# A decoder layer on one core: attention steps in a new order, two buffers for the reciprocal, and softmax weights turned through DRAM

## Chip, cores and metric

One core of a Trainium2 chip runs the whole program. The metric is the device time of one execution in microseconds (us). TensorE (PE) does the matrix products, VectorE (DVE), ScalarE (ACT) and GpSimd (POOL) the work on vectors; SP and ACT issue the transfers.

## What is computed

The reference is a post-norm decoder layer on 4 sequences of 512 tokens, width 512. It has three parts, each added to its input and normalised: a gated slot attention with 16 heads, a cross attention with the context, and a quantised feed-forward network with Walsh-Hadamard turns. The change lies in the first part, of which this is the core:

```python
z = jax.lax.cumlogsumexp(s, axis=2)
g = jnp.exp(jnp.concatenate([z[:, :, :1], z[:, :, :-1]], axis=2) - z)
p = jnp.exp(s - z)
def step_k(hk, x):
    q_t, k_t, p_t, g_t = x
    hk = hk * g_t[:, :, None, :] + k_t[..., None] * p_t[:, :, None, :]
    return (hk, jnp.einsum('bhk,bhkm->bhm', q_t, hk))
pvT = jax.nn.softmax(okT, axis=-1)
def step_v(hv, x):
    pv_t, v_t, p_t, g_t = x
    hv = hv * g_t[..., None] + p_t[..., None] * v_t[:, :, None, :]
    return (hv, jnp.einsum('bhm,bhmv->bhv', pv_t, hv))
```

## The kernel before

The first part is a loop of 32 steps (STEPS). A step is one pair of heads of one sequence: 128 rows of heads and slots, 512 tokens. The two scans of the reference are turned into matrix products over four blocks of 128 tokens: a causal product inside a block and a state that is carried from block to block. With E = exp(s) and Z its running sum over the tokens, dividing by Z takes the place of the gates, so the reciprocal of Z (the tile ZT) multiplies the scores (OKM) ahead of the softmax, and the softmax weights (WT) behind it.

Each engine walks through the same list of (stage, step), made by `attention_order` from a table of stage names: ALONE for steps 0 to 24, STEP from 25 on, where work of the cross attention stands between the stages (`beside`). Stages in OF_NEXT work for the step after the one whose round it is, and `turn_og`, `turn_o` and `y` for the step before. An engine does its instructions in just this order, and waits in it; each of them waits on counters that the others raise.

The stages of a round, as PE sees them:

- `q`, `k`, `s`, `vg0` to `vg3` are projections, in three passes of high and low parts (`passes`, L482 to L497): 12 matmuls of 128x512 for each of the seven.
- `states` (L561) makes the sums that are carried for the scores, `scores` (L553) the products of queries and keys, `ok` (L575, L580) the scores over the slots, `sums` (L568) the sums carried for the values.
- `turn_ok` (L588) turns the scaled scores on PE so that DVE can take maxima over slots (L1180, L1183); ACT takes the exponential (OKN, L909).
- `turn_w` (L595) turns OKN back with four transposes on PE; DVE multiplies the result out of a bank of PSUM by ZT into WT (L1189). `weights` (L604, L612) multiplies WT with E and with the carried sums, DVE masks the result into AM (L1198), and `values` (L618) multiplies it with V.
- `y` is the output projection of the step before, 24 matmuls.

For steps 2 to 23 (`moved`) some turns are not done on PE: keys (Kt), exponentials (Et) and the gated output (AM, in stage `turn_og`) are stored to DRAM, read back in another order, and turned by DVE in blocks of 32 by 32. Keys and exponentials are sent by SP (L1603 to L1621), the output by ACT (`values_out` L849, `values_in` L854).

PE's results go to eight banks of PSUM. `take` hands out the one due longest, and PE waits there until its last user has read it.

DVE makes ZT for the next step inside stage `vg1`: a running sum (L1137) and a reciprocal (L1140). It may begin only when the multiplication of L1189 has read the old ZT.

Of the kernel before, what the change touches and what calls it, by code (L numbers as in the profile page):

```python
# [60 lines left out]
def turned(n):  # L61
# [5 lines left out]
ALONE = ("states", "q", "k", "tern", "ok", "sums", "load_x", "turn_ok", "s", "turn_og", "vg0", "turn_w", "turn_o",  # L67
        "tern", "vg1", "vg2", "tern", "y", "scores", "weights", "turn_k", "turn_e", "values", "keys", "vg3")
STEP = ("states", "q", "k", "tern", "load_x", "ok", "sums", "turn_o", "s", "turn_ok", "vg0", "turn_w", "tern", "vg1",
        "y", "vg2", "scores", "weights", "values", "keys", "tern", "vg3")  # L70
OF_NEXT = ("q", "k", "s", "vg0", "vg1", "vg2", "vg3", "keys", "scores", "turn_e", "turn_k")
# [45 lines left out]

PLACED = [stage for stage in STEP if stage not in ("scores", "sums", "load_x", "tern")]


def attention_order():

    for stage in OF_NEXT[:9]:
# [11 lines left out]
SEAM = (("states", 31), ("turn_o", 30), ("sums", 31), ("ok", 31), ("y", 30), ("turn_ok", 31), ("unit", 0), ("unit",  # L135
        1), ("turn_w", 31), ("unit", 2), ("weights", 31), ("unit", 3), ("values", 31), ("unit", 4), ("turn_o", 31),
# [3 lines left out]
IN_UNITS = IN_SEAM + len(SEAM)  # L140


def seam_order():

    for p, item in enumerate(SEAM):
        if item and item[0] == "unit":
            yield from ffn_place(item[1])
        elif item:
            yield item
        yield from beside(IN_SEAM + p)  # L150
# [4 lines left out]
    dict(ctx=396, centre=400, n1=406, qk=407, qk_out=409, x101=414, x101_out=415, energy=417, energy_out=418,  # L155
# [70 lines left out]
const_in vec_in raw0_in raw1_in am0_in am1_in og0_in og1_in v_in u_in y_in0 y_in1 y_in2 y_in3 ctx_in xw_in w3_in0 w3_in1 w3_in2 w3_store out_done  # L226
# [1549 lines left out]
```

## Time and profile before

| what | us |
|---|---|
| three timed runs | 1483.97, 1485.65, 1485.66 |
| median | 1485.65 |
| span of the profiled execution (first to last instruction) | 1483.3 |
| PE busy in it | 1448.3 |
| DVE busy | 1091.2 |
| ACT busy | 637.7 |
| POOL busy | 435.9 |

The record gives no whole time of its own for the profiled execution beside the span, and the three runs lie 0.7 to 2.4 us above that span. A timeline row is: start, duration, engine, line, operation, tiles out<-in, shape, how many were merged, and in brackets the idle time before it with what ended it. PE's durations overlap, since matmuls are pipelined, so what one costs is read from start to start.

### The profile page before, as it was taken

The page shows a single profiled execution, that of the slowest core. Times are in us where ns is not written, and L with a number is a line of the kernel's source. Part 1 is how long each engine was busy: PE and PEld are TensorE (multiplying, and loading weights), DVE is VectorE, ACT ScalarE, POOL GpSimd, SP SyncE. Part 2 cuts the span into 40 slices and gives each one's busy share as a digit, 9 for nine tenths or more (in the row PEclk, how much of TensorE's full clock was granted, in tenths as well). Part 3 has the DMA queues.
Part 4 walks back from the last instruction along what each step waited for, and adds up shares of the span by engine and source line. Part 5 has one row for each costly group of instructions (what it writes and reads, how often), then busy time and mean ns, then how long its engine had stood idle before and what let it go on. Part 6 is the DMA issues. An engine that isn't in the chain of part 4 may idle for free.

```text
span 1483.3 us, 23970 instructions
## 1 busy us (share of the span) xinstructions
PE 1448.3 (98%) x9240; PEld 1167.8 (79%) x9240; DVE 1091.2 (74%) x2062; ACT 637.7 (43%) x1205; POOL 435.9 (29%) x283
## 2 busy tenths in 40 slices
PE   8999999999999999999999999999999999999998
PEld 6888888888888888888888888878888646666675
DVE  5567766666667777777677687688787886977788
ACT  4333333333324333333333334234343466776775
POOL 0311011211205445435554423221421343333320
PEclk9999999999999999999999999999999999999999
DMA  4554433443524444435555311101211225444452
GB/s 158 176 138 128 120 97 104 124 119 94 152 71 136 118 139 132 132 110 130 163 157 165 118 44 51 51 8 36 78 44 35 88 79 184 122 129 144 154 172 92
DMA packets 213297, 166.53 MB, mean 112 GB/s; under 512 B 89664, under 2 KB 174528, under 8 KB 213184
## 3 DMA queue, kind: packets, MB, share of 16 engines
q1 hardware_dynamic: 191920, 133.27, 30.4%
q10 hardware_dynamic: 21264, 31.73, 7.2%
q8 instruction: 74, 1.21, 0.3%
q14 instruction: 39, 0.32, 0.1%
HBM read 115.02 MB, written 49.94 MB: 111 GB/s over the span
## 4 chain that ended last, share of the span: by engine, by line
PE 85%; DVE 7%; DMA 2%; POOL 2%; ACT 2%; issue 1%; SPq 0%; POOLq 0%; ACTq 0%; DVEq 0%
PE bank L490 17%; PE bank L496 17%; PE bank L493 17%; PE bank L723 6%; PE bank L618 4%; PE bank L738 4%; PE bank L759 3%; PE bank L580 2%; PE bank L553 2%; PE bank L604 2%; DVE AM L1198 1%; PE bank L575 1%; PE bank L561 1%; PE bank L588 1%; DVE OKM L1176 1%
## 5 line engine op out<-in xcount | busy, mean ns | idle before, releaser
L490 PE MATMUL bank<-Wh,X 128*128 128x512 f32 x512 | 205.6, 402 | 0.1
L496 PE MATMUL bank<-Wh,X 128*128 128x512 f32 x512 | 200.0, 391 | 0.0
L493 PE MATMUL bank<-Wl,X 128*128 128x512 f32 x512 | 199.3, 389 | 0.0
L490 PE MATMUL bank<-X,Wh 128*128 128x512 f32 x384 | 156.4, 407 | 6.3 <-ACT Wh L816 6.3
L1512 POOL TENSOR_TENSOR Wl<-RAW,Wh 128x512 fp32r<-128x512 f32 (+1 forms) x65 | 112.1, 1734 | 135.9 <-ACT Wh L816 135.8
L496 PE MATMUL bank<-X,Wl 128*128 128x512 f32 x384 | 150.8, 393 | 0.0
L493 PE MATMUL bank<-X,Wh 128*128 128x512 f32 x384 | 150.2, 391 | 0.0
L1535 POOL TENSOR_TENSOR sm<-sm,half 128x8 f32<-128x8 f32 x31 | 51.0, 1647 | 328.1 <-DVE sm L1223 328.1
L1558 POOL TENSOR_TENSOR LO<-M,HI 128x512 fp32r<-128x512 f32 x64 | 82.6, 1291 | 160.3 <-PE bank L732 128.0
L878 ACT ACTIVATE V<-bank 128x256 f32<-128x256 f32 x128 | 48.7, 381 | 182.1 <-PE bank L496 181.8
L723 PE MATMUL bank<-XT,W 128*128 128x512 bf16 x512 | 121.9, 381 | 0.6 <-DVE GS L1381 0.6
L1520 POOL TENSOR_SCALAR RAW<-RAW 128x1024 f32<-128x1024 f32 x24 | 88.9, 3704 | 92.4 <-ACT RAW L839 92.4
L496 PEld LDWEIGHTS bank<-Wh,X 128*128 128x128 f32 x512 | 96.1, 188 | 20.9
L493 PEld LDWEIGHTS bank<-Wl,X 128*128 128x128 f32 x512 | 96.4, 188 | 18.0
L490 PEld LDWEIGHTS bank<-Wh,X 128*128 128x128 f32 x512 | 96.3, 188 | 18.0 <-ACT Kt L886 0.4
L916 ACT ACTIVATE OG<-bank 128x512 f32<-128x512 f32 x64 | 38.2, 597 | 166.8 <-PE bank L618 166.8
L1140 DVE RECIPROCAL ZT<-ZT 128x512 f32<-128x512 f32 x32 | 107.3, 3353 | 1.1
L490 PE MATMUL bank<-Woh,OTh 128*128 128x512 f32 x256 | 100.0, 391 | 0.0
L493 PE MATMUL bank<-Wol,OTh 128*128 128x512 f32 x256 | 99.6, 389 | 0.0
L496 PE MATMUL bank<-Woh,OTl 128*128 128x512 f32 x256 | 99.6, 389 | 0.0
L1176 DVE TENSOR_TENSOR OKM<-bank,ZT 128x512 f32<-128x512 f32 x32 | 22.1, 691 | 95.9 <-PE bank L580 95.9
L723 PEld LDWEIGHTS bank<-XT,W 128*128 128x128 bf16 x512 | 48.9, 98 | 53.8 <-issue 5.1
(223 smaller groups left out, 3280.9 us busy)
## 6 DMA issues: line engine op xcount, KB each, us to landing
z_scratch<-EV SPq DMA_DIRECT2D x64, 256.0 KB, 2.0
Z<-z_scratch SPq DMA_DIRECT2D x16, 1024.0 KB, 5.8
o_scratch<-OG ACTq DMA_DIRECT2D x96, 128.0 KB, 2.4
AM<-o_scratch ACTq DMA_DIRECT2D x24, 512.0 KB, 4.7
RAW<-wgT SPq DMA_DIRECT2D x16, 512.0 KB, 4.6
RAW<-wuT SPq DMA_DIRECT2D x16, 512.0 KB, 4.4
RAW<-wdT SPq DMA_DIRECT2D x16, 512.0 KB, 4.4
RAW<-Wo SPq DMA_DIRECT2D x14, 512.0 KB, 4.4
```

What stands on the lines that cost most here:

```text
L490: engine.matmul(o, lh(c), rh(c), start=c == 0, stop=False)
L493: engine.matmul(o, lh(c), rl(c), start=False, stop=False)
L496: last = engine.matmul(o, ll(c), rh(c), start=False, stop=c == n - 1)
L618: mm = engine.matmul(bo[h][:, 128 * i:128 * i + 128], AM[:, h, i, :], V[:, par, i, 128 * h:128 * h + 128], start=False, stop=i == 3)
L723: mm = engine.matmul(bk[:], w[:, c, 128 * j:128 * j + 128], XT[b % 3][:, c, :], start=c == 0, stop=c == 3)
L738: mm = engine.matmul(bh[:, 128 * c:128 * c + 128], Z[:, i % 2, 4 * q + c, :], C[:, 4, :], start=True, stop=True)
L878: engine.activation(V[:, par, i, :], bk[:, 0:256], ACT.Copy).then_inc(S["v_evac"], 1)
L1140: engine.reciprocal(ZT[:], ZT[:]).then_inc(S["z_recip"], 1)
L1512: engine.tensor_tensor(lo, r, hi, ALU.subtract).then_inc(S["w_lo_g"], 1)
L1520: engine.tensor_scalar(r, r, MAGIC - 1.0, MAGIC + 1.0, ALU.max, ALU.min).then_inc(S["w3_clip"], 1)
L1535: engine.tensor_tensor(smv[:, 4, :], smv[:, 3, :], half[:, 0:8], ALU.pow).then_inc(S["o_rstd"], 1)
L1558: engine.tensor_tensor(LO[:, n % 2, :], M[n % 3], HI[:, n % 3, :], ALU.subtract).then_inc(S["h_lo"], 1)
```

## The change

1. ALONE and STEP are written anew. In ALONE, `s` stands between `sums` and `turn_ok`; `q` follows `turn_ok`; `states`, for the next step, stands with `scores` and `weights` near the end; the running sum and the reciprocal are stages of their own (`scan`, `recip`), ahead of `vg0`. `weights` is cut in two (`carried` is its second half), and `mask`, `gates`, `new_vg`, `new_wo` are stages of their own.
2. ZT gets a twin, ZT1; steps take turns. The running sum no longer waits for this step's WT.
3. For steps 2 to 23 the four transposes of `turn_w` are gone from PE. ACT stores OKN to DRAM (`w_out`), and reads it back in blocks with four transfers (`w_in`); DVE turns it in place and multiplies it by the reciprocal (`w_done`).
4. The four counters of the loads of Y become one, and some places of the cross attention move.

```diff
-ALONE = ("states", "q", "k", "tern", "ok", "sums", "load_x", "turn_ok", "s", "turn_og", "vg0", "turn_w", "turn_o",
-        "tern", "vg1", "vg2", "tern", "y", "scores", "weights", "turn_k", "turn_e", "values", "keys", "vg3")
+ALONE = ("k", "tern", "ok", "gates", "sums", "load_x", "s", "turn_ok", "scan", "recip", "w_out", "q", "vg0",
+        "turn_w", "turn_og", "vg1", "turn_o", "turn_k", "w_in", "tern", "turn_e", "w_done", "vg2", "keys", "vg3", "tern", "y",
+        "states", "scores", "weights", "new_vg", "carried", "mask", "values", "new_wo")
...
+        ZT1 = sb("ZT1", [128, 512], F, G)
+        way_w = nc.dram_tensor("weights_scratch", (128, 512), F).ap()
+        ZTS = (ZT1[:], ZT[:])
...
-                elif stage == "turn_w":
+                elif stage == "turn_w" and not moved(n):
                     bw = take(("w", n), (S["w_evac"], n + 1))
...
+                if stage == "s" and 2 <= n < MOVED + 2:
+                    values_out(n - 2)
+                if stage == "scan" and 2 <= n < MOVED + 2:
+                    values_in(n - 2)
...
+                elif stage == "w_out" and moved(n):
+                    act.wait_ge(S["ok_exp"], n + 1)
+                    act.wait_ge(S["w_in"], 64 * (n - 2))
+                    engine.dma_start(way_w, OKN[:]).then_inc(S["w_stored"], 16)
+                elif stage == "w_in" and moved(n):
+                    act.wait_ge(S["w_stored"], 16 * (n - 1))
+                    act.wait_ge(S["ov_sum"], 2 * n)
+                    src = way_w.rearrange("(a r) (i b c) -> r i a b c", a=4, i=4, b=4)
+                    for b in range(4):
+                        engine.dma_start(WT[32 * b:32 * b + 32].rearrange("p (i a c) -> p i a c", i=4, a=4),
+                                         src[:, :, :, b]).then_inc(S["w_in"], 16)
...
+                elif stage == "scan":
+                    dve.wait_ge(S["e_exp"], n + 1)
+                    dve.wait_ge(S["w_evac"], n - 1)
...
+                elif stage == "recip":
+                    dve.wait_ge(S["z_scan"], n + 1)
+                    engine.reciprocal(ZTS[par], ZTS[par]).then_inc(S["z_recip"], 1)
...
+                elif stage == "w_done" and moved(n):
+                    dve.wait_ge(S["w_in"], 64 * (n - 1))
+                    engine.transpose(WT[:], WT[:]).then_inc(S["w_turned"], 1)
+                    dve.wait_ge(S["w_turned"], n + 1)
+                    engine.tensor_tensor(WT[:], WT[:], ZTS[par], ALU.mult).then_inc(S["w_evac"], 1)
```

**PE, from the scores to their turn.** Before, a turned product of OKM follows the carried sums at once (L580 is `ok`, L568 `sums`, L588 `turn_ok`, L490 the first pass of `s`):

```order
L580 MATMUL bank<-AM,Et 64x128 x7
L568 MATMUL bank<-V,Et 64x128 [waits v_evac,hk_evac]
L568 MATMUL bank<-V,Et 64x128 x5
L588 MATMUL bank<-C,OKM 128x128 [waits ok_norm]
L588 MATMUL bank<-C,OKM 128x128 x3
L490 MATMUL bank<-X,Wh 128x512 [waits w_lo_g,u_made]
```

Now the first pass of `s` (L506) follows the sums (L584), and the turn (L604) comes behind the twelfth matmul of `s`, the row of L512 here:

```order
L596 MATMUL bank<-AM,Et 64x128 x7
L584 MATMUL bank<-V,Et 64x128 x6
L506 MATMUL bank<-X,Wh 128x512 [waits w_lo_g]
L509 MATMUL bank<-X,Wh 128x512
L512 MATMUL bank<-X,Wl 128x512
...
L604 MATMUL bank<-C,OKM 128x128 [waits ok_norm]
L604 MATMUL bank<-C,OKM 128x128 x3
```

The wait for OKM (`ok_norm`) has moved from behind 6 short products to behind those and 12 long ones.

**ACT, from the exponential to the third value block.** Before (L909 the exponential, L878 and L880 the two reads of a value bank, L923 the output's high part):

```order
L854 DMA AM<-o_scratch 128x1024 [waits ok_sum,o_stored]
L909 ACTIVATE OKN<-OKN 128x512 [waits ok_less_max]
L872 ACTIVATE ET<-ET 128x512 [waits s_clip]
L878 ACTIVATE V<-bank 128x256 [waits proj_vg]
L880 ACTIVATE U<-bank 128x256
L923 ACTIVATE OTh<-AM 128x512 [waits ot_made]
L923 ACTIVATE OTh<-AM 128x512
```

Now (L928 the exponential, L932 `w_out`, L953 the high part, L938 `w_in`):

```order
L928 ACTIVATE OKN<-OKN 128x512 [waits ok_less_max]
L873 DMA AM<-o_scratch 128x1024 [waits ok_sum,o_stored]
L932 DMA weights_scratch<-OKN 128x512 [waits w_in,ok_exp]
L884 ACTIVATE QP<-bank 128x512 [waits proj_q]
...
L953 ACTIVATE OTh<-AM 128x512 [waits ot_made]
L953 ACTIVATE OTh<-AM 128x512
L938 DMA WT<-weights_scratch 32x16x32 [waits w_stored]
L938 DMA WT<-weights_scratch 32x16x32 x3
```

ACT's queue has gained a store and four loads, and the loads stand behind the output's high part, which waits for DVE's turn of AM (`ot_made`).

**DVE, from the reciprocal to the second mask.** Now, with what stands around `w_done` (L1227, L1229; L1139 turns AM, L1173 reads value banks, L1293 adds `y`, L1193 adds the states, L1233 masks):

```order
L1168 RECIPROCAL ZT<-ZT 128x512 [waits z_scan]
...
L1139 STREAM_TRANSPOSE AM<-AM 128x1024 [waits ot_in]
L1280 TENSOR_TENSOR OTl<-AM,OTh 128x512 [waits o_hi] x2
L1143 STREAM_TRANSPOSE Kt<-Kt 128x384 [waits kt_in]
L1148 STREAM_TRANSPOSE Et<-Et 128x512 [waits hk_mm,et_in]
L1227 STREAM_TRANSPOSE WT<-WT 128x512 [waits w_in]
L1229 TENSOR_TENSOR WT<-WT,ZT 128x512 [waits w_turned]
L1173 SCALAR_TENSOR_TENSOR U<-U,bank 128x256 [waits g_tanh] x2
L1293 TENSOR_TENSOR Y<-Y,bank 128x512 [waits y_add,y_mm]
L1193 TENSOR_TENSOR HK<-bank,HK 64x64 [waits hk_add,hk_evac]
L1233 TENSOR_TENSOR AM<-bank,C 128x512 [waits weights] x2
```

The transfers of WT end in a wait (`w_in`) on DVE, and behind it queue the last two value banks, the four additions of `y`, the states and the mask that `values` on PE waits for.

## Rows read from the trace of the kernel before

**Rows 1.** The page, parts 1 and 2: busy time of engines, granted clock of PE.
```profile
PE 1448.3 (98%) x9240; PEld 1167.8 (79%) x9240; DVE 1091.2 (74%) x2062; ACT 637.7 (43%) x1205; POOL 435.9 (29%) x283
...
PEclk9999999999999999999999999999999999999999
```
**Rows 2.** Timeline of PE, 253 to 290 us: one round, from `scores` to `scores`.
```profile
252.87 1.16 PE L553 MATMUL bank<-QP,KT 64*128 64x128 f32 x16
254.76 0.84 PE L612 MATMUL bank<-HV,WT 64*128 64x128 f32 x12
...
286.56 1.16 PE L553 MATMUL bank<-QP,KT 64*128 64x128 f32 x16
```
**Rows 3.** The same view, around `turn_w`.
```profile
274.90 0.40 PE L496 MATMUL bank<-Wh,X 128*128 128x512 f32 x1
275.13 0.60 PE L595 MATMUL bank<-C,OKN 128*128 128x128 f32 x4
275.49 0.48 PE L490 MATMUL bank<-Wh,X 128*128 128x512 f32 x1
275.81 0.39 PE L493 MATMUL bank<-Wl,X 128*128 128x512 f32 x1
```
**Rows 4.** Waits of PE over the span: who for whom, us, times, longest.
```profile
PE bank L588 <- DVE OKM L1176: 0.9, 4, 0.2
```
**Rows 5.** Timeline of PE, 253 to 290 us: from `sums` to `turn_ok`.
```profile
268.19 0.82 PE L568 MATMUL bank<-V,Et 128*64 128x128 f32 x12
269.15 0.66 PE L588 MATMUL bank<-C,OKM 128*128 128x128 f32 x4
```
**Rows 6.** Timeline of PE, 876 to 880 us: `sums` with another product behind it.
```profile
877.32 0.83 PE L568 MATMUL bank<-V,Et 128*64 128x128 f32 x12
878.07 1.09 PE L628 MATMUL bank<-C,OG 128*128 128x128 f32 x8
```
**Rows 7.** Timeline of DVE, 300 to 334 us.
```profile
303.59 0.68 DVE L1180 TENSOR_REDUCE sm<-bank 128x8 f32<-128x512 f32 x1
...
307.55 1.25 DVE L1109 STREAM_TRANSPOSE AM<-AM 128x1024 f32<-128x1024 f32 x1 [0.57 <-DMA AM<-o_scratch]
...
310.04 0.69 DVE L1189 TENSOR_TENSOR WT<-bank,ZT 128x512 f32<-128x512 f32 x1
...
312.64 1.22 DVE L1137 TENSOR_TENSOR_SCAN ZT<-C,ET 128x512 f32<-128x512 f32 x1
...
317.16 0.69 DVE L1142 SCALAR_TENSOR_TENSOR U<-U,bank 128x256 f32<-128x256 f32 x2
317.76 1.94 DVE L1257 TENSOR_TENSOR Y<-Y,bank 128x512 f32<-128x512 f32 x3
...
322.36 1.29 DVE L1198 TENSOR_TENSOR AM<-bank,C 128x512 f32<-128x512 f32 x2 [0.62 <-PE bank L604]
...
324.05 0.67 DVE L1118 STREAM_TRANSPOSE Et<-Et 128x512 f32<-128x512 f32 x1
...
331.40 0.94 DVE L1165 TENSOR_TENSOR HK<-bank,HK 64x64 f32<-64x64 f32 x4
```
**Rows 8.** Timeline of SP, 300 to 334 us: four loads of the same form.
```profile
310.81 2.60 SPq L1621 DMA_DIRECT2D Et<-e_scratch  x4
```
**Rows 9.** Timeline of ACT, 300 to 334 us (ACTq: transfers that it issues).
```profile
309.55 1.16 ACT L923 ACTIVATE OTh<-AM 128x512 fp32r<-128x512 f32 x2
...
331.44 1.78 ACTq L849 DMA_DIRECT2D o_scratch<-OG  x4
```
**Rows 10.** Source view of L854 (AM<-o_scratch on ACT's queue, 512 KB, 24 of them).
```profile
DMA to landing us min/median/max: 3.1/4.7/6.6
```
**Rows 11.** Transfers by line: count, KB each, median us to landing.
```profile
e_scratch<-ET SPq DMA_DIRECT2D x22, 256.0 KB, 3.9
```
**Rows 12.** Source view of L1621 (Et<-e_scratch, 64 KB each, 88 of them).
```profile
DMA to landing us min/median/max: 2.2/2.6/4.3
```
**Rows 13.** Timeline of POOL, 420 to 520 us: one piece of the ternary weights.
```profile
487.52 3.62 POOL L1520 TENSOR_SCALAR RAW<-RAW 128x1024 f32<-128x1024 f32 x1 [1.79 <-ACT RAW L839]
```

More of the change, by code:

```diff
@@ L63, in turned @@
     return sum(not moved(m) for m in range(n))
[L67 to L71 removed]
+ALONE = ("k", "tern", "ok", "gates", "sums", "load_x", "s", "turn_ok", "scan", "recip", "w_out", "q", "vg0",
+        "turn_w", "turn_og", "vg1", "turn_o", "turn_k", "w_in", "tern", "turn_e", "w_done", "vg2", "keys", "vg3", "tern", "y",
+        "states", "scores", "weights", "new_vg", "carried", "mask", "values", "new_wo")
+STEP = ("gates", "states", "q", "k", "tern", "load_x", "ok", "sums", "turn_o", "s", "turn_ok", "vg0", "turn_w", "tern", "scan", "recip", "vg1",
+        "y", "new_wo", "vg2", "scores", "weights", "carried", "values", "mask", "gates_now", "keys", "tern",
+        "vg3", "new_vg")
+BEFORE = ("q", "k", "s", "vg0", "vg1", "vg2", "vg3", "keys", "scan", "states", "scores", "mask", "recip")
+OF_NEXT = ("q", "k", "s", "vg0", "scan", "recip", "vg1", "vg2", "vg3", "keys", "scores", "turn_e", "turn_k", "new_vg", "mask")
 def step_order(n, tasks):
@@ L114, in raw_tasks @@
     yield STEPS - 1, ("WO", LOADS - 1)
-PLACED = [stage for stage in STEP if stage not in ("scores", "sums", "load_x", "tern")]
+PLACED = [stage for stage in STEP if stage not in ("scores", "sums", "gates", "gates_now", "mask", "scan", "recip", "w_out", "w_in", "w_done", "new_vg", "new_wo", "carried", "load_x", "tern")]
 def attention_order():
-    for stage in OF_NEXT[:9]:
+    for stage in BEFORE:
         yield stage, 0
@@ L132, in attention_order @@
                 place += 1
-SEAM = (("states", 31), ("turn_o", 30), ("sums", 31), ("ok", 31), ("y", 30), ("turn_ok", 31), ("unit", 0), ("unit",
-        1), ("turn_w", 31), ("unit", 2), ("weights", 31), ("unit", 3), ("values", 31), ("unit", 4), ("turn_o", 31),
+        for place in range(place, len(PLACED) * (n + 1)):
+            yield from beside(place)
+SEAM = (("states", 31), ("turn_o", 30), ("sums", 31), ("ok", 31), ("y", 30), ("new_wo", 30), ("turn_ok", 31), ("unit", 0), ("unit",
+        1), ("turn_w", 31), ("unit", 2), ("weights", 31), ("carried", 31), ("unit", 3), ("values", 31), ("unit", 4), ("turn_o", 31),
         ("unit", 5), ("y", 31))
@@ L606, in attend @@
                                 mm.then_inc(S["weights"], 1)
+                elif stage == "carried":
+                    bo = [bank("o", n, h) for h in range(2)]
                     pe.wait_ge(S["hv_add"], 3 * n + 3)
@@ L1155, in attend @@
                 smv = sm[:, par]
[L1156 to L1159 removed]
+                if stage == "states":
                     bh = bank("hk", n)
@@ L1458, in attention @@
             def attention(stage, n):
-                if stage in ("q", "k", "s", "vg0", "vg1", "vg2", "vg3"):
+                if stage in ("q", "k", "s", "scan", "recip", "vg0", "vg1", "vg2", "vg3"):
                     project(stage, n)
```

71 lines of the change are left out of this document (36 added, 35 removed).

## The prediction

> **What bounds the kernel now.** I read the page first: PE is busy for 98% of the span at the full clock of 2.4 GHz, DVE for 74% [rows 1]. So a round of the attention lasts as long as PE's own list of work, and a change gains what it takes off that list or out of its gaps, unless another engine, in its fixed order, comes to be late. The timeline of PE then gives the length of a round: from one `scores` to the next, 286.56 - 252.87 = 33.69 us [rows 2]. Within it a matmul of 128x512 follows the one before at 0.23 us, as 274.90 to 275.13 shows [rows 3]; this pitch prices everything below. The view of waits is of little use here: it holds DVE's OKM to account for 0.9 us in the whole span [rows 4], though the gap ahead of `turn_ok` comes in every round, because the modelled ends of pipelined matmuls cover it.
>
> **The transposes that go.** In `turn_w` four transposes start at 275.13, the next projection at 275.49, its second pass at 275.81 [rows 3]. Without them the second pass would come one pitch after 275.13, at 275.36. So a round loses 0.36 us of transposes and 0.09 us of change-over: 0.45 us. There are 22 such rounds (steps 2 to 23): **-9.9 us**. All of it lies on PE's path.
>
> **The gap ahead of turn_ok.** `sums` starts at 268.19 and `turn_ok` at 269.15, 0.96 us later [rows 5]; where another product follows, the same `sums` takes 878.07 - 877.32 = 0.75 us [rows 6]. The 0.21 us are the wait for OKM. With `s` in between, 12 x 0.23 = 2.8 us of PE work covers OKM's multiplication, of the size of 0.69 us [rows 7], so the wait goes in the 25 rounds that use ALONE: **-5.2 us**. If that cover were gone, 0.21 us per round would be back. `turn_ok` now stands alone between long matmuls, which costs one change-over (0.09 us), and `states` joins `scores`, which saves one: nil.
>
> **The gap ahead of values** stays: `carried` follows `weights` as its second half did, and the masks still come between.
>
> **What DVE and ACT get.** DVE's multiplication into WT (0.69 us [rows 7]) stays in kind; added is a turn in place of WT, of the shape of Et's, 0.67 us. At 74% [rows 1], some 25 us of a round of 33.7, DVE has room by amount; the question is order. Nor does ACT lack time (43% [rows 1]), but its queue gains a store and four loads, the loads with 2.60 us of issue, by the same form on SP [rows 8]. SP keeps its list; its loads of new weights move within a round and are not late, since each has at least one projection ahead of its use.
>
> **The chain that decides.** I follow it from the end of `turn_ok` on PE to the second mask, for which PE waits before `values`. PE's cover, to the end of `weights`: `q` 2.8, four value blocks 11.0, `y` 24 x 0.23 = 5.5, `states` 0.6 (six short products at the 0.09 of a transpose), `scores` and first half of `weights` 254.76 - 252.87 = 1.9 [rows 2]: 21.8 us. The chain, durations from [rows 7 to 9] but for the landings:
>
> - DVE: maximum and difference, 2 x 0.69 = 1.4; running sum and reciprocal, 317.16 - 312.64 = 4.5; one value bank, a reduction and a small product, 0.4 + 0.7 + 0.2 = 1.3. Total 7.2. The running sum needs exp(s) from ACT, which is ready by then.
> - AM's turn, 1.25. Its data are stored by ACT behind the gates (1.78 of issue) and read back in 4.7 at the median [rows 10]. By the same counting that is about 0.5 after DVE is ready: 0.5.
> - ACT's high part of the output 1.16; then `w_in` may issue. Its store was made 6 us earlier, against 3.9 to land [rows 11]. The last of the four loads goes out 3 x 0.65 = 1.95 later and lands in 2.6, as Et's do [rows 12].
> - DVE: turn and multiplication 1.4, two value banks 0.7, four additions of `y` 2.6, states 0.94.
>
> Sum 7.2 + 0.5 + 1.25 + 1.16 + 1.95 + 2.6 + 1.4 + 0.7 + 2.6 + 0.94 = 20.3 us, and half a microsecond for a dozen hand-overs: 20.8 against 21.8. So the chain has about **1.0 us to spare**, and in a round without trouble WT costs nothing. The landing is the unknown. Its bounds are 2.2 (least of Et's) and 6.6 us (most of AM's, on ACT's own queue); I take 2.6, the median of the form that is nearest in size and shape. Up to 3.6 us it is hidden; beyond, each further microsecond is a microsecond of PE.
>
> **What is lost again.** Where three pieces of the ternary weights fall into a round, the last one's store on ACT waits for POOL to finish the piece before it, 3.6 us and more [rows 13]; that piece now starts behind `w_in`, so ACT reaches the copy of the states late. That is some 6 rounds at 0.3 us, and landings above 3.6 us in perhaps a fifth of the rounds at 0.3: **+3 us**. At the start `states` of step 0 no longer has `scores` ahead of it: +0.6 as an estimate, within the 0.95 us that `scores` takes there (half of the 1.9 above). Steps 25 to 31, the seam and the feed-forward part keep their order, so their gaps stay; bound +-2.
>
> Sum: -9.9 - 5.2 + 3 + 0.6 = -11.5; with the tail open on both sides I put it at **-12**. The span was 1483.3, so 1471.3 in that execution. The runs' median is 1485.65, 2.35 above that span, and a difference carries over: **1473.6 us**.
>
> **Rivals.**
>
> *The new wait takes the place of the old one.* If loads of WT land like AM's, 4.7 us [rows 10], they are 1.1 us past what is covered, and every one of the 22 rounds has PE waiting at `values` behind DVE's four additions and two masks: 22 x 1.1 = 24 against 15 gained, so +9: 1495. It decides from a landing of 3.6 us, and cancels the gain at 4.3, which is the most that Et's ever took [rows 12]. For it: DRAM and the 16 engines get 22 stores and 88 loads more, and the loads sit on ACT's queue behind 512 KB of AM. Against it: 88 loads of just this form have a median of 2.6, with the other traffic running. The Trainium skill speaks for this rival: the page "VectorE: DVE Perf Modes", section "Rules for kernel authors", advises TensorE for a 128x128 transpose if PSUM may hold the result, and its section "The three transpose paths" calls a plain strided DMA copy a trap. By that rule the edit goes the wrong way; the rows say that a transpose on PE costs 0.09 us of the one engine that is full, and the DMA's microseconds cost nothing while they are covered.
>
> *Half the gain goes back through ACT.* ACT's fixed order now holds `w_in` and its wait ahead of the reads of `vg2` and `vg3`, so banks come free late and PE waits for one at `states` or `weights`. For 22 rounds at 0.3 us that gives 6.6 us back on top: 1480. For it: the margin of 1.0 us is thin. Against: the banks of `vg2` are wanted at `scores`, several microseconds later.
>
> *Only the transposes count.* If the wait for OKM turns up again elsewhere (DVE now gates the output before it, so OKM or the maximum may come late), the gain is 9.9 less the 3.6 lost: 1479.
>
> *More than forecast.* With no loss at all and the rounds with new output weights freed of DVE's scaling ahead of the mask, -16: 1469.6.
>
> **How the numbers follow.** A measurement of this kernel tells about 0.2%, 3 us, from no change. Forecast (1469 to 1477) 0.55; more than that 0.08; only the transposes 0.12; half given back 0.12; the new wait 0.13. All but the last lie below 1482.7, but the edges of the two weak cases and the light end of the wait (landings near 4.0) reach past it: faster 0.82, same 0.08, slower 0.10. The range leaves out the heavier half of the new wait and the far edge of the best case: 1467 to 1484.
>
> **What would show it.** Right: no L595-like transposes between `vg0` and `vg1` in rounds of steps 2 to 23; `sums` followed by the next product after 0.75 us; rounds of 33.0 us instead of 33.69; WT's loads landing in under 3.6 us; DVE done with the states' additions before `weights` ends on PE. Wrong: a gap over 0.95 us ahead of `values`, with DVE's additions of `y` bunched up behind a wait for WT; or PE waiting at `scores` or `weights` for a value bank or a `y` bank. A saving of more than 17 us would mean that I missed a gap; rounds longer than 33.7 that the loads are the new bound.

## The result and the profile after

The changed kernel took **1512.04 us** (median of 4 runs, 1510.16 to 1515.83); the kernel before, on the same chip, 1485.66 (4 runs, 1483.97 to 1487.04). The ratio is 1.0182, with a 95% interval of 1.0168 to 1.0197: slower by 26 us, where 12 us less were forecast. Here and below a time is the median of the executions of a kernel in the chip's faster state; single slow ones are left out. The profiled execution of the changed kernel is the longest of its four: its span is 1514.0 us, 30.7 more than before's 1483.3.

The page of the changed kernel, against [rows 1] (busy times; transfers of ACT's queue, q10; the chain that ended last, by engine):

```profile
PE 1451.0 (96%) x9118; PEld 1171.2 (77%) x9152; DVE 1104.3 (73%) x2084; ACT 635.1 (42%) x1205; POOL 442.4 (29%) x283
...
q10 hardware_dynamic: 70896, 43.27, 10.6%
...
PE 63%; DMA 12%; DVE 12%; ACT 4%; POOL 3%; ACTq 3%; issue 3%; SPq 1%; POOLq 0%; DVEq 0%
```

The same two lines of the kernel before:

```profile
q10 hardware_dynamic: 21264, 31.73, 7.2%
...
PE 85%; DVE 7%; DMA 2%; POOL 2%; ACT 2%; issue 1%; SPq 0%; POOLq 0%; ACTq 0%; DVEq 0%
```

The engines are busy for nearly the same time (DVE for 13 us more); ACT's queue carries 49,632 more packets, and PE, which was 85% of the chain, is 63% of it. DMA and DVE have come in: some of the work that PE's list covered is covered no more.

Timeline of PE after, one round without trouble, against [rows 2, 3, 5]:

```profile
223.97 1.16 PE L569 MATMUL bank<-QP,KT 64*128 64x128 f32 x16
...
233.15 0.83 PE L584 MATMUL bank<-V,Et 128*64 128x128 f32 x12
233.90 0.50 PE L506 MATMUL bank<-X,Wh 128*128 128x512 f32 x1
...
236.80 0.60 PE L604 MATMUL bank<-C,OKM 128*128 128x128 f32 x4
237.15 0.48 PE L506 MATMUL bank<-X,Wh 128*128 128x512 f32 x1
237.47 0.40 PE L509 MATMUL bank<-X,Wh 128*128 128x512 f32 x1
...
257.09 1.16 PE L569 MATMUL bank<-QP,KT 64*128 64x128 f32 x16
```

From `scores` to `scores` it is 33.12 us, `sums` is followed after 0.75, and no transposes of OKN stand in it: the forecast round of 33.0, almost. But only 6 of the 22 rounds with the trip (from `scores` of step 2 to `scores` of step 24) are like that; the other 16 take 33.4 to 40.4. The two ends of that stretch:

```profile
89.99 1.16 PE L569 MATMUL bank<-QP,KT 64*128 64x128 f32 x16
855.57 1.16 PE L569 MATMUL bank<-QP,KT 64*128 64x128 f32 x16
```

and in the kernel before:

```profile
84.37 1.16 PE L553 MATMUL bank<-QP,KT 64*128 64x128 f32 x16
826.69 1.16 PE L553 MATMUL bank<-QP,KT 64*128 64x128 f32 x16
```

By these marks the 30.7 us lie in three places: the start 5.6 (89.99 - 84.37), the 22 rounds 23.3 (765.6 against 742.3), everything after 1.8. But the marks do not stand at the same work in the two kernels. In the new order the last value block (`vg3`) and `states` of a step stand ahead of its `scores`, in the old order behind:

```profile
89.23 0.83 PE L577 MATMUL bank<-Et,Kt 128*128 128x128 f32 x6
```

That is 12 x 0.23 = 2.8 and 89.99 - 89.23 = 0.8, some 3.5 us of PE's work that has only moved from behind the marks to ahead of them. Without it the start costs about 2 us, the 22 rounds 23.3 (both of their marks move alike), and what comes after them about 5.3. PE's waits after, us in all, times, longest, against [rows 4]:

```profile
PE bank L637 <- DVE AM L1233: 14.1, 12, 2.7
...
PE bank L506 <- DVE OTl L1280: 6.3, 6, 1.6
PE bank L621 <- DVE Y L1293: 5.8, 7, 1.1
PE bank L506 <- ACT Kt L907: 3.2, 1, 3.2
```

The second mask (AM), the output's low part (OTl), the sums of `y` and a late Kt are what PE waits for, besides the first weights (Wh), for which both kernels wait alike.

**How a round goes wrong, first form.** The timelines of the changed kernel around 495 us, ACT first:

```profile
487.24 2.02 ACTq L938 DMA_DIRECT2D WT<-weights_scratch  x3
...
489.99 1.25 ACT L858 ACTIVATE RAW<-RAW,half,ws 128x1024 f32<-128x1024 f32 x1 [2.21 <-issue]
...
496.54 1.24 ACT L858 ACTIVATE RAW<-RAW,half,ws 128x1024 f32<-128x1024 f32 x1 [4.21 <-POOL BW L1559]
497.69 0.43 ACT L920 ACTIVATE HK<-bank 64x64 f32<-64x64 f32 x2
```

POOL, which makes the piece ternary:

```profile
491.32 3.62 POOL L1556 TENSOR_SCALAR RAW<-RAW 128x1024 f32<-128x1024 f32 x1 [13.74 <-ACT RAW L858]
495.02 1.04 POOL L1559 TENSOR_SCALAR BW<-RAW 128x1024 bf16<-128x1024 f32 x1
```

DVE, the states and the second mask:

```profile
498.15 0.95 DVE L1193 TENSOR_TENSOR HK<-bank,HK 64x64 f32<-64x64 f32 x4 [2.19 <-ACT HK L920]
499.13 1.29 DVE L1233 TENSOR_TENSOR AM<-bank,C 128x512 f32<-128x512 f32 x2
```

PE, the values:

```profile
499.88 3.38 PE L637 MATMUL bank<-V,AM 128*128 128x128 f32 x16 [2.18 <-DVE AM L1233]
```

ACT issues WT's loads, and only then rounds a ternary piece (L858), after 2.21 us in which it did nothing but issue; POOL gets it at 491.32 and needs 4.7 us; the next piece on ACT waits for that, in front of the copy of the states (L920); DVE adds the states late and masks late, and PE stands for 2.2 us. Then PE pays again. Two stretches in the view of windows (columns: the stretch, its length, busy us of PE, PEld, DVE, ACT and POOL, PEclk as a share of 2.4 GHz, DMA share, GB/s):

```profile
497.00:500.00 3.00, 0.82 (x15) 0.62 (x12) 1.76 (x6) 1.10 (x3) 2.14 (x1) 1.00 0.52 175
500.40:503.80 3.40, 3.40 (x16) 3.30 (x15) 0.46 (x2) 1.11 (x2) 2.12 (x2) 0.51 0.04 8
```

After a stall of 2.2 us, 3.4 us run at 1.2 GHz instead of 2.4, and cost 1.7 more. The 22 rounds have four such stretches: behind the waits of 2.18, 2.21 and 2.17 us for the mask, in steps 14, 17 and 22, and behind the 3.24 for Kt in step 23. Behind the waits of up to 1.6 us the clock stayed at 2.4.

**Second form.** ACT around 205 us:

```profile
201.54 2.79 ACTq L868 DMA_DIRECT2D o_scratch<-OG  x4
...
210.01 0.34 ACTq L873 DMA_DIRECT2D AM<-o_scratch  x1
```

SP at the same time:

```profile
201.48 0.33 SPq L1730 DMA_DIRECT2D RAW<-wuT  x1
...
202.32 0.45 SPq L1730 DMA_DIRECT2D RAW<-wuT  x1
```

The gated output is stored while two loads of 512 KB start; its read (L873), which has to wait for that store, goes out 8.5 us after the store's first issue (4.2 in the clean round above, 236.22 to 240.38). AM, OTl, `w_in` behind them, WT and the sums of `y` are all late: that round took 34.66 us. Steps 5 and 9 are the only ones where two loads of 512 KB start within 1.2 us of the store's first issue, and they have the longest delays, 8.5 us both. This part belongs to the order and not to W's trip: without the trip (e1 below) the reads of these two steps go out 8.45 and 8.21 us after the store, and the rounds still take 34.23 and 34.86.

### The profile page after: what moved, and what is told of

Same layout as the page of the kernel before. It is cut to its first block, busy times and chain, and to the rows that moved or that the text cites. A ratio compares the mean times of both kernels' runs of the same rounds, so it can differ in the third digit from the quotient of the medians.

```text
span 1514.0 us, 23969 instructions
## 1 busy us (share of the span) xinstructions
PE 1451.0 (96%) x9118; PEld 1171.2 (77%) x9152; DVE 1104.3 (73%) x2084; ACT 635.1 (42%) x1205; POOL 442.4 (29%) x283
## 4 chain that ended last, share of the span: by engine, by line
PE 63%; DMA 12%; DVE 12%; ACT 4%; POOL 3%; ACTq 3%; issue 3%; SPq 1%; POOLq 0%; DVEq 0%
PE bank L506 11%; PE bank L512 11%; PE bank L509 11%; PE bank L742 6%; PE bank L637 4%; DMA AM<-o_scratch 4%; PE bank L757 4%; DMA o_scratch<-OG 3%; PE bank L778 3%; PE bank L596 2%; DVE OG L1269 2%; DMA e_scratch<-ET 2%; POOL RAW L1556 1%; ACTq L868 1%; DVE AM L1233 1%
## 5 line engine op out<-in xcount | busy, mean ns | idle before, releaser
L506 PE MATMUL bank<-Wh,X 128*128 128x512 f32 x512 | 201.3, 393 | 0.1
L512 PE MATMUL bank<-Wh,X 128*128 128x512 f32 x512 | 199.5, 390 | 0.0
L506 PE MATMUL bank<-X,Wh 128*128 128x512 f32 x384 | 161.3, 420 | 6.4 <-ACT Wh L835 6.4
L1548 POOL TENSOR_TENSOR Wl<-RAW,Wh 128x512 fp32r<-128x512 f32 (+1 forms) x65 | 115.7, 1787 | 164.0 <-ACT Wh L835 164.0
L1571 POOL TENSOR_TENSOR sm<-sm,half 128x8 f32<-128x8 f32 x31 | 54.8, 1769 | 357.2 <-DVE sm L1258 357.2
L509 PE MATMUL bank<-X,Wh 128*128 128x512 f32 x384 | 152.2, 396 | 0.0
L512 PE MATMUL bank<-X,Wl 128*128 128x512 f32 x384 | 151.9, 396 | 0.0
L742 PE MATMUL bank<-XT,W 128*128 128x512 bf16 x492 | 117.6, 379 | 1.8 <-DVE GS L1417 0.6
L512 PEld LDWEIGHTS bank<-Wh,X 128*128 128x128 f32 x512 | 96.1, 188 | 20.4
L506 PEld LDWEIGHTS bank<-Wh,X 128*128 128x128 f32 x512 | 96.1, 188 | 19.6 <-ACT Kt L907 0.4
L506 PE MATMUL bank<-Woh,OTh 128*128 128x512 f32 x256 | 101.6, 397 | 9.7 <-DVE OTl L1280 6.3
L512 PE MATMUL bank<-Woh,OTl 128*128 128x512 f32 x256 | 100.3, 392 | 0.0
L1293 DVE TENSOR_TENSOR Y<-Y,bank 128x512 f32<-128x512 f32 x128 | 81.7, 681 | 18.3 <-PE bank L512 18.2
L506 PEld LDWEIGHTS bank<-X,Wh 128*128 128x128 f32 x384 | 73.6, 192 | 23.7 <-ACT Wh L835 6.4
```

Of the source, the lines that this page charges most:

```text
L506: engine.matmul(o, lh(c), rh(c), start=c == 0, stop=False)
L509: engine.matmul(o, lh(c), rl(c), start=False, stop=False)
L512: last = engine.matmul(o, ll(c), rh(c), start=False, stop=c == n - 1)
L742: mm = engine.matmul(bk[:], w[:, c, 128 * j:128 * j + 128], XT[b % 3][:, c, :], start=c == 0, stop=c == 3)
L1293: engine.tensor_tensor(yo, yo, bank("y", n, i)[:], ALU.add).then_inc(S["y_add"], 1)
L1548: engine.tensor_tensor(lo, r, hi, ALU.subtract).then_inc(S["w_lo_g"], 1)
```

## The experiments

Theories: **T1**, a ternary piece stands on ACT ahead of the copy of HK; **T2**, the trips of other tiles (the output above all) land late; **T3**, the DRAM turn of W: **T3a** the time of the engine that issues it, **T3b** WT's own landing, **T3c** its traffic; **T4**, the order by itself; **T5**, formed on the way, below. All kernels do the whole computation, some with idle work on top. Ratios are to the kernel before on the same chip.

| run | time, us | ratio (95%) | `scores` of step 2 at | 22 rounds | rest |
|---|---|---|---|---|---|
| before | 1485.66 | | 84.37 | 742.3 | 656.6 |
| after | 1512.04 | 1.0168 to 1.0197 | 89.99 | 765.6 | 658.4 |
| e1_order_only | 1491.94 | 1.0025 to 1.0054 | 89.58 | 747.5 | 655.3 |
| e5_turn_only | 1501.96 | 1.0087 to 1.0118 | 85.05 | 759.2 | 656.0 |
| e2_tern_late | 1500.04 | 1.0057 to 1.0118 | 89.62 | 754.5 | 658.5 |
| e4_weights_on_sp | 1502.86 | 1.0099 to 1.0129 | 90.09 | 753.1 | 656.7 |
| e6_both | 1502.53 | 1.0092 to 1.0126 | 89.02 | 750.8 | 656.3 |
| e7_weights_first | 1499.04 | 1.0079 to 1.0109 | 89.17 | 752.6 | 656.1 |
| e8_order_tern_late | 1491.84 | 1.0029 to 1.0057 | 89.09 | 746.1 | 655.2 |
| e9_idle_trip | 1500.94 | 1.0090 to 1.0120 | 84.88 | 759.1 | 657.1 |
| e10_idle_on_sp | 1501.63 | 1.0094 to 1.0133 | 84.64 | 759.4 | 655.0 |
| e12_idle_act | 1496.39 | 1.0058 to 1.0090 | 84.33 | 754.4 | 657.1 |
| e11_turn_on_sp | 1511.53 | 1.0164 to 1.0201 | 85.40 | 765.4 | 657.8 |
| e16_before_wo_late | 1519.42 | 1.0206 to 1.0241 | 84.86 | 769.1 | 663.6 |
| e13_idle_wo_late | 1520.17 | 1.0215 to 1.0249 | 84.81 | 769.0 | 663.3 |
| e15_turn_wo_late | 1517.06 | 1.0187 to 1.0221 | 84.88 | 762.9 | 668.0 |
| e14_loads_on_sp_wo_late | 1516.78 | 1.0191 to 1.0221 | 85.73 | 765.7 | 664.1 |
| e18_idle_wo_mask | 1489.70 | 1.0017 to 1.0036 | 84.86 | 746.5 | 655.6 |
| e17_turn_wo_mask | 1487.46 | 1.0001 to 1.0024 | 84.99 | 741.9 | 658.9 |
| e20_ten_steps | 1493.49 | 1.0026 to 1.0054 | 85.04 | 749.3 | 657.8 |

The last three columns are of the profiled execution, read like the two pairs of `scores` rows above; a profiled execution can lie some us off the median (e1 2.3 and e2 4.4 above it, e6 4.6 below). In the kernels with the new order (after, e1, e2, e4, e6, e7, e8) the first of them holds the 3.5 us that have moved, and the last lacks them.

### The two halves apart

**e1_order_only**: everything but the DRAM turn. `moved_w` stands in place of `moved` at W's store, loads, turn and transposes:

```diff
+def moved_w(n):
+    return False
```

> The new order and the second reciprocal buffer alone; the softmax weights of all steps are turned on TensorE as before. It keeps the new order's late pieces (a ternary piece on ScalarE ahead of the copy of HK, the gate product's trip with its reading issue behind a wait) and drops the DRAM turn of W. T3 (the DRAM turn of W and its traffic are what costs): the order alone keeps its gain of 5.2 us ahead of turn_ok, so about 1480 us, within 1476 to 1484. T1/T2/T4 (the order puts other work too late: the ternary pieces ahead of the copy of HK, about 2.2 us and some half clock in each of 6 rounds; the trip of the gate product): the loss stays, and the 9.9 us of transposes come back on top, so 1510 to 1524 us.

**e5_turn_only**: the old tables, with the second ZT and the DRAM turn put in:

```diff
-"turn_ok", "s", "turn_og", "vg0", "turn_w", "turn_o",
-        "tern", "vg1", "vg2", "tern", "y",
+"turn_ok", "s", "w_out", "turn_og", "vg0", "turn_w", "turn_o",
+        "w_in", "tern", "vg1", "vg2", "tern", "w_done", "y",
```

> The old order, with the second reciprocal buffer and with W of steps 2 to 23 turned through DRAM and VectorE (store issued behind S, loads behind turn_o, turn and product ahead of y). T3 (the DRAM turn costs whatever the order): no better than before, 1486 to 1510 us, with waits of VectorE for WT and later landings of AM, Et and Kt in the trace. T1/T2/T4 (the new order is at fault): the 22 transposes groups go, 0.45 us each, so 1476 us, within 1472 to 1482.

Neither is as any theory had it. The order alone costs 6 us, the turn alone 16, both 26: both halves lose, the turn in either order. Their clean rounds are shorter than before's: 33.57 in e1, 33.22 in e5, against 33.69 before and 33.12 with both. The loss lies in single rounds; e5's is 16.9 in the rounds, where 22 x 0.46 = 10 should have been gained. The order's, in its profiled execution, is about 1.7 at the start (5.2 less the moved 3.5), 5.2 in the 22 rounds and about 2 behind them. Its largest single loss is the last of the rounds, 38.1 us. There PE turns the keys of step 24, the first that do not go through DRAM, and ACT copies them (Kt) behind a ternary piece, so that PE waits, with a stretch at 1.2 GHz behind it; ACT and PE in e1:

```profile
824.20 1.23 ACT L862 ACTIVATE RAW<-RAW,half,ws 128x1024 f32<-128x1024 f32 x1
```

```profile
826.39 0.50 PE L510 MATMUL bank<-Wh,X 128*128 128x512 f32 x1 [1.87 <-ACT Kt L911]
```

With the trip the same wait is the 3.2 us for Kt in the list above, and the round takes 40.4.

### In the changed kernel: the piece, and who issues

**e2_tern_late** moves the third piece of a step behind `states`; **e4_weights_on_sp** moves W's five issues to SP; **e6_both** does both; **e7_weights_first** puts W's loads ahead of Et's on SP and DVE besides.

```diff
-"vg2", "keys", "vg3", "tern", "y", "states", "scores"
+"vg2", "keys", "vg3", "y", "states", "tern", "scores"
...
+sends += [(place, sent, n - (sent[0] == "w")) for sent in ("e_out", "w_out", "k_in", "e_in", "w_in")
```

> The changed kernel, with the third ternary piece of a step moved from ahead of y to behind states, on all engines. T1 (the pieces that block ScalarE ahead of the copy of HK, in the six rounds of steps 12, 13, 15, 16, 17 and 21, are the loss): TensorE's waits for the second mask (14.1 us in 12) drop below 5 us, the stretches at half clock behind them go, so 1512 minus 9 to 18: 1494 to 1503 us. T2/T3 (the trips through DRAM): those rounds keep most of their excess, 1506 to 1513 us. If the piece is only late elsewhere then (its own results are wanted at the end of the round): above 1512.

> The changed kernel, with the store and the four loads of W issued on SyncE's queue instead of ScalarE's (order there: store of E, store of W, load of Kt, loads of Et, loads of W). T3a (what costs is ScalarE's time: 3.0 us of issues a round, which block the pieces behind them): every round gets that time back on ScalarE, 1497 to 1505 us. T3b/T2 (what costs is the transfers' landing, not who issues them): 1508 to 1516 us. If SyncE's wait for the store of W holds back Kt and Et: slower, 1516 to 1530 us, with waits of TensorE for Kt and Et.

> The changed kernel with both moves at once: the third ternary piece behind states (alone 1500.0 us, 12 less than the change) and the store and loads of W issued by SyncE (alone 1502.9 us, 9 less). If ScalarE's queue is late from two causes that add (T1 the piece ahead of the copy of HK, T3a the 3.0 us of issues): 1491 us, within 1487 to 1496. If both moves relieve the same wait: 1499 to 1502 us.

> The kernel with both moves, and in addition W's loads ahead of Et's in SyncE's queue, with W's turn and product ahead of Et's turn on VectorE. With W's issues on SyncE the trace showed TensorE waiting for the last sum of y 10.6 us in 12 rounds, and VectorE idle for WT up to 3.1 us ahead of those sums. T3b (WT lands too late for the sums of y): 5 to 9 us below the kernel with both moves, 1480 to 1488 us. Rival (the transfers share what they have, Et is late instead and states wait): within 2 us of the kernel with both moves.

T1 holds for about 12 of the 26 us (the five executions of e2 spread from 1490.6 to 1504.4): PE's wait for the second mask falls from 14.1 us to this, of which 3.9 stand behind step 25 in e1 too:

```profile
PE bank L637 <- DVE AM L1233: 4.5, 6, 2.7
```

T3a holds for 9. But the two do not add: e6 is no better than e2. In its place stands another wait, in PE's waits of e4:

```profile
PE bank L621 <- DVE Y L1282: 10.6, 12, 1.1
```

In e6 it is 8.5 us in 9 rounds, and OTl costs 4.1. In e4 and e6 DVE waits for WT ahead of the sums of `y`, so these end after PE's last pass of `y`. e7 brings WT earlier, and the wait shrinks, but OTl's grows (PE's waits of e7):

```profile
PE bank L506 <- DVE OTl L1269: 6.5, 7, 2.4
...
PE bank L621 <- DVE Y L1282: 5.2, 11, 0.6
```

T3b is so far right that WT is late; 3.5 us came of it instead of 5 to 9, and the intervals of e6 and e7 meet. What is left in e7 above e1 is 7 us, and the 10 of the transposes that should have come on top.

**e8_order_tern_late** is e1 with e2's move:

> The new order with W turned on TensorE (1491.9 us), and the third ternary piece behind states. T1 (the piece ahead of the copy of HK is the order's own loss too): 1485 to 1489 us. T2 (the order's loss is the start, the gate product's trip and the Kt of step 24): 1490 to 1494 us.

1491.84 against 1491.94: without the trip, the third piece has room where it stood. In these rounds T1 is no property of the order alone but of the order and the trip's issues together.

### What the trip costs when nobody uses it

**e9_idle_trip**: the kernel before, plus W's trip into a spare tile; PE still turns W. **e10_idle_on_sp**: the same trip issued by SP. **e12_idle_act**: no trip, but five copies on ACT of about that length.

```diff
+                elif stage == "w_in" and moved(n):
+                    act.wait_ge(S["w_stored"], n - 1)
+                    for b in range(4):
...
+                        engine.activation(WT2[:], OKN[:], ACT.Copy).then_inc(S["w_in"], 1)
```

> The kernel before, with all of W's traffic added and nothing that uses it: in steps 2 to 23 ScalarE stores the exponentials and loads them back transposed by blocks into a spare tile, at the places of the kernel that has the DRAM turn in the old order, while W is still turned on TensorE. T3a (issues on ScalarE and traffic cost, whoever waits for W): most of the 26 us by which that kernel missed its 1476 us comes on top of the kernel before, 1500 to 1512 us. T3b (only the wait for WT and VectorE's extra work cost): 1484 to 1489 us.

> The kernel before with W's idle trip (stored and loaded into a spare tile that nobody reads, W still turned on TensorE), now issued by SyncE, in the order store of W, store of E, loads of W, loads of Kt, loads of Et. The same trip issued by ScalarE cost 16 us, all of it in three rounds in which the issues stood ahead of a ternary piece. T3a (ScalarE's time): nearly all of it goes, 1484 to 1488 us. T3c (the traffic itself slows the loads of RAW): 1494 to 1501 us stay.

> The kernel before with no trip of W at all, and in its place as much time of ScalarE: at the store's place one copy of 128 columns (about 0.3 us), at the loads' place four copies of 512 columns (about 0.6 us each, 2.5 us) into a spare tile, with W turned on TensorE. T3a (ScalarE's time is what costs): the 16 us of the idle trip come back, 1495 to 1502 us. T3c (the traffic): 1484 to 1488 us.

The idle trip costs 16 us whoever issues it (16.2 and 16.7 against before on the same chips), and plain work on an ACT that was 43% busy costs 11: its busy time grows from 637.7 us to 693.3, 2.5 a round. In e9 all of it is in three rounds, of steps 13, 17 and 22, with 37.2, 41.7 and 39.8 us; the others take 33.7 to 33.9. In e12 it is the same three, with 36.5, 38.0 and 39.3, and in each of them PE waits 2.8 us for the second mask. The timelines of e9 around the mask of the last of the three, ACT first:

```profile
761.76 2.65 ACTq L921 DMA_DIRECT2D WT<-weights_scratch  x4
...
765.13 1.25 ACT L841 ACTIVATE RAW<-RAW,half,ws 128x1024 f32<-128x1024 f32 x1 [4.13 <-issue]
```

SP:

```profile
771.23 0.37 SPq L1701 DMA_DIRECT2D RAW<-Wo  x1
```

POOL, on the piece whose buffer that load takes:

```profile
770.16 1.04 POOL L1537 TENSOR_SCALAR BW<-RAW 128x1024 bf16<-128x1024 f32 x1
```

DVE, the scaling of Wo and the mask:

```profile
775.80 1.37 DVE L1098 TENSOR_SCALAR RAW<-RAW,gwc 128x1024 f32<-128x1024 f32 x1 [4.48 <-DMA RAW<-Wo]
777.09 1.27 DVE L1212 TENSOR_TENSOR AM<-bank,C 128x512 f32<-128x512 f32 x2
```

PE, `scores` and `values`:

```profile
770.53 1.16 PE L555 MATMUL bank<-QP,KT 64*128 64x128 f32 x16
777.82 3.11 PE L620 MATMUL bank<-V,AM 128*128 128x128 f32 x16 [4.56 <-DVE AM L1212]
```

The same place of the kernel before, on SP (`scores` starts there at 759.02):

```profile
755.73 0.63 SPq L1687 DMA_DIRECT2D RAW<-Wo  x1
```

and on DVE:

```profile
760.74 0.75 DVE L1085 TENSOR_SCALAR RAW<-RAW,gwc 128x1024 f32<-128x1024 f32 x1 [0.88 <-DMA RAW<-Wo]
761.41 1.28 DVE L1198 TENSOR_TENSOR AM<-bank,C 128x512 f32<-128x512 f32 x2
```

There is the chain (**T5**): a ternary piece on ACT behind W's loads, POOL's 4.7 us on it, its buffer free, SP's load of the new set's Wo into that buffer, DVE's scaling of Wo, and behind that, in DVE's order, the second mask. Before, the piece is on ACT 9.7 us ahead of `scores` (at 749.37), Wo's load is issued 3.3 us ahead of it, and DVE waits 0.88; in e9 the piece comes 5.4 us ahead, the load 0.7 us behind `scores`, 4 us later, DVE waits 4.48, and PE 4.56 with a stretch at 1.2 GHz behind it. With SP as the issuer, SP's own list makes Wo late, 3.2 us behind `scores`, though POOL was done with the buffer at 765.9; SP's queue in e10, where W's, Kt's and Et's loads stand in front:

```profile
763.96 2.60 SPq L1623 DMA_DIRECT2D WT<-weights_scratch  x4
...
772.01 0.63 SPq L1702 DMA_DIRECT2D RAW<-Wo  x1
```

The Trainium skill says, on its page "DMA: Bandwidth & Descriptors", section "Issuing engines are not separate DMA queues", that transfers issued from SP and ACT run on the same 16 engines and interleave, and that spreading them saves only the sequencer's issue time. e9 and e10 agree in their totals; e12, which has no transfer, shows that time on ACT alone brings 11 of the 16 us. Whether the other 5 are longer issues or the traffic, no run parts.

**e11_turn_on_sp** is e5 with the trip on SP, W's loads ahead of Kt's and Et's:

> The old order with W turned through DRAM and VectorE, and the trip issued by SyncE, W's loads ahead of those of Kt and Et (in the old order Kt and Et are turned after the weights). Issued by ScalarE this kernel took 1502.0 us; its clean rounds were 33.22 us, 0.46 less than before's 33.69. T3a: with ScalarE's 3.0 us back all rounds are clean, 1485.7 minus 22 x 0.46: 1475.6 us, within 1473 to 1480. T3b (WT lands too late even so): 1482 to 1492 us, with waits for WT ahead of y. T3c (traffic): above 1490 us.

A miss: 10 us worse than e5. PE waits 17.4 us in 17 for the sums of `y`: W's loads wait in SP's list behind loads of RAW and for W's store (55 us in 20), and WT comes later than from ACT (DVE waits 16.0 us for it in 11 rounds, against 2.2 in 5 in e5). The chain to the mask is still there too (11.5 us in 5).

### Taking the chain away

**e16_before_wo_late** (control), **e13_idle_wo_late**, **e15_turn_wo_late** and **e14_loads_on_sp_wo_late** are the kernel before, e9, e5 and e5 with W's loads on SP, with the new Wo taken behind `values`:

```diff
-"turn_k", "turn_e", "values", "keys", "vg3")
+"turn_k", "turn_e", "values", "new_wo", "keys", "vg3")
```

> Control: the kernel before with only the new set's Wo moved behind the values. In the kernel before the chain is just covered (VectorE waits 1.1 us for Wo's load in all), so nothing is to be won: 1484.5 to 1486.5 us. If the move itself costs (the pair of V and G weights behind it is late), above 1488 us.

> The kernel before with W's idle trip on ScalarE (1500.9 us), and the new set's Wo taken out of its load buffer behind the values instead of behind y on all engines, so that VectorE's wait for its load no longer stands ahead of the second mask. T5 (the chain third ternary piece, buffer, load of Wo, VectorE, mask is what every extra microsecond on ScalarE or SyncE breaks): the three rounds of 37.2, 41.7 and 39.8 us become 33.7 to 34.5, and the time 1485 to 1488 us. T3c (traffic or ScalarE's time at large): 1495 to 1502 us.

> The old order with W turned through DRAM, issued by ScalarE (1502.0 us), with Wo behind the values. T5: the two rounds of about 41 us go, 7.5 us each, 1485 to 1489 us; the rest above 1475.6 us is then the trip itself (W's wait ahead of the sums of y, rounds of 34.4 to 35.2 us in steps 11 to 15). T3c: no better than 1498 us.

> As the kernel before this one in the list, but W's four loads issued by SyncE ahead of those of Kt and Et; W's store stays on ScalarE right behind its exponential. Meant to beat both kernels: ScalarE keeps only 0.4 us of the 3.0. If ScalarE's lateness is what is left: 1475 to 1480 us. If W's landing is (SyncE holds RAW loads in front of W's loads): 1485 to 1495 us.

The place was badly chosen: the move costs 34 us by itself. Wo keeps its buffer longer, the second half of the V and G weights is loaded late, and ACT has its copy in front of HK's: in the control's round of step 21 ACT waits 4.7 us for that load, and DVE 6.6 for ACT's copy of HK.

Still the pair answers the question: against its control the idle trip now costs 0.8 us instead of 16.2, and the turn in use gains 2.4; with W's loads on SP besides (e14) it gains no more. Since HK's waits might hide something, two more runs put Wo only behind the second mask, **e18_idle_wo_mask** (e9) and **e17_turn_wo_mask** (e5):

```diff
-"tern", "y", "scores", "weights", "turn_k"
+"tern", "y", "scores", "weights", "new_wo", "turn_k"
```

> The kernel before with W's idle trip on ScalarE (1500.9 us), and the new set's Wo one place later: behind the weights' stage, so that VectorE does the second mask first and then waits for Wo's load. T5 (the chain to that mask): 1485 to 1489 us, and no wait of TensorE over 1 us for the second mask in steps 13, 17 and 22. T3c (traffic or ScalarE's time at large): 1497 to 1502 us.

> The old order with W turned through DRAM by ScalarE's queue (1502.0 us), and the new set's Wo behind the second mask. T5: the two rounds of about 41 us and the half clock behind them go, and what the transposes gave is seen: 1478 to 1484 us, faster than both kernels. If the wait only moves to the values, the states or HK: 1488 to 1500 us.

The idle trip: 16 us become 4. The turn: 1501.96 becomes 1487.46, which makes up 14.5 us and is 0.1% above before. DVE in e18 masks first and waits afterwards, where only the turns of Kt and Et stand next behind it, and PE goes on:

```profile
764.86 1.29 DVE L1215 TENSOR_TENSOR AM<-bank,C 128x512 f32<-128x512 f32 x2 [1.29 <-PE bank L609]
766.91 1.38 DVE L1101 TENSOR_SCALAR RAW<-RAW,gwc 128x1024 f32<-128x1024 f32 x1 [0.76 <-DMA RAW<-Wo]
```

PE waits no more for the second mask in these 22 rounds. T5 is shown for the old order. No run has Wo in this place without the trip; but in the kernel before, the three rounds are together only 0.8 us longer than the others, so the move alone has little to win. For the changed kernel T5 says nothing: there Wo is taken behind the values. e17 is no gain all the same: 9 of its 22 rounds are above 33.5, mostly with PE at the sums of `y` (4.5 us in 7) or a late HK or Et.

**e20_ten_steps**: e5 with the trip in ten steps only, picked by e5's short rounds.

```diff
+BY_DRAM = (2, 3, 4, 5, 6, 9, 10, 16, 18, 19)
```

> The kernel before (order and Wo as they were) with W turned through DRAM and VectorE in ten steps only, 2 to 6, 9, 10, 16, 18 and 19, whose rounds took 33.2 us in the trace of the old order with the trip in all steps; TensorE turns W in the others. If the price of the transposes holds and the loss belongs to the rounds with late pieces: ten times 0.46 us less, 1481 us, within 1480 to 1483, faster than both kernels. If the trip costs in the rounds that follow too: 1484 to 1490 us.

A miss; the steps were picked wrongly: `values` of a step stand behind the next `scores`, so the trip of step 16 gains in its own round and is paid for in the round of step 17, which was left out for its own 40.9 us in e5. That round took 41.6 us. DVE there:

```profile
594.87 1.33 DVE L1110 TENSOR_SCALAR RAW<-RAW,gwc 128x1024 f32<-128x1024 f32 x1 [4.18 <-DMA RAW<-Wo]
```

No version beat the kernel before.

## Why the prediction was wrong, point by point

- **Transposes that go, -9.9.** Right: clean rounds lost 0.45 us from e1 to after (33.57, 33.12) and 0.47 from before to e5 (33.69, 33.22).
- **Gap ahead of turn_ok, -5.2.** Half right: `sums` is followed after 0.75 us as forecast, yet a clean round of e1 is only 0.12 us shorter than before's. The change-over of the `turn_ok` that now stands alone costs 0.09 (237.15 to 237.47 is 0.32, where 0.23 is the pitch), and nothing was saved at `states` to pay for it. So about -2.6 in 22 rounds.
- **Start, +0.6.** Mis-sized, by less than the 5.6 us between the marks: 3.5 of them are work that has moved. Of the other 2, PE stands 1.2 us in front of `states` of step 0 (the four transposes ahead of it start at 28.60 and take 0.36), which waits for Et, and the first projections run at a pitch of 0.43 us instead of 0.23 until 12.1 us, before until 9.4:

```profile
30.15 0.91 PE L577 MATMUL bank<-Et,Kt 128*128 128x128 f32 x6 [0.95 <-ACT Et L912]
```

- **"Nor does ACT lack time (43%)", and SP's loads "are not late".** The first is the step that failed. Room by amount says nothing of the places where a queue's next entry is already due. In the changed kernel, taking the five issues off ACT gave back 9 us (e4), and taking the ternary piece from ahead of the copy of the states 12 (e2); in the old order 2.5 us of ACT's time in each round cost 11 us, at 46% busy (e12). That SP's loads are not late failed in the old order (Wo, e9); for the changed kernel no run tests it.
- **Landing of WT, 2.6.** Right: 2.8 at the median, 4.8 at most. The rival with 4.7 us on every round did not come about, since clean rounds exist. But WT's store landed in 5.0 at the median instead of 3.9, and DVE does wait for WT in 16 of the 22 rounds, in clean ones too (1.84 and 1.55 us in steps 3 and 4), so that what comes late ahead of WT goes straight on to the sums of `y`; the source view of L938:

```profile
  DVE WT L1227: 27.9, 16
```

- **The chain with 1.0 us to spare.** Right in that a clean round has no wait of PE, and its members were the right ones, but 16 of 22 rounds are not clean. The row that I priced at 0.5 us, AM's turn, starts 8.6 us after its store's first issue in the clean round, and 13.1 in step 9, where the store meets two loads of RAW (second form above); WT queues behind it.
- **"What is lost again", +3.** The term that decides. It named the third piece's store ahead of the copy of the states, 6 rounds at 0.3 us. In the rows above it is 2.2 us and 1.7 of half clock; five rounds hold 9.4 us of such waits, three of them with half clock behind, and e2 shows 12 us. With the late trips and the late Kt the 16 long rounds hold 37 us above 33.1, where 3 were forecast. No wait was expected long enough to bring the clock down, so the clock stood at nothing.
- **The tail, +-2.** Steps 25 to 31 do not quite keep their order, since STEP was written anew too: what comes behind the rounds costs about 5.3 us in the profiled execution, 2.2 in e1's.
- **Which rival.** The new wait in the old one's place was the rival on the right side, but for another reason. The Trainium skill's rule for it (page "VectorE: DVE Perf Modes", section "Rules for kernel authors": a 128x128 transpose belongs on TensorE if PSUM may hold the result) turned out right here: 1501.96 with the turn alone. The slowness of a strided copy, of which the same page of the Trainium skill warns in its section "The three transpose paths", was not what did it in the old order: an idle trip cost as much, and plain copies on ACT two thirds of it.

Open stays how the loss in the changed kernel divides between WT's lateness and the output's trip: no run took the latter away alone, and e6 and e7 show that waits take each other's place. e1 bounds it from one side: the order with the output's late trip but without W's costs 6 us, and the other 20 come only with W's trip.

## What to carry to other kernels

Before a few microseconds are put on an engine that is "43% busy", look up in its order what stands behind the new entry, and follow that entry's buffers to the engine that is full: here from ACT over POOL, a buffer, SP's load and DVE's order to PE. When a stall of PE is priced, look at the granted clock behind it: here each of the four of 2.2 us and more in the rounds cost some 1.7 us on top, those up to 1.6 nothing. Compare two orders between marks that stand at the same work. And where a wait for a load stands ahead of something urgent in an engine's order, put it behind first: that took the cost of the idle trip from 16 us to 4.

## What the runs showed of the hardware

I had not counted on the clock. In the changed kernel TensorE's granted clock fell to 1.2 GHz behind a stall of 2.2 us and stayed there for the 3.4 us of the row above; the kernel before, in the same 22 rounds, had a granted clock of 2.4 throughout and no wait above 0.4 us. Nor had I expected that in the old order moving five issues from ACT's queue to SP's would change nothing (1500.94 and 1501.63), while about as much work on ACT without any transfer costs 11 us: for two thirds of that loss it was the engines' order, and not the transfers, that had no room.
